# An extra, unused gather by GpSimd ahead of the expert loop of a gated attention and mixture-of-experts block

## What was changed

GpSimd gets a list of the row numbers 0 to 127, one per partition. After its last small operation of the routing, and after the low parts of the first expert's weights are done, it issues an indirect gather of those 128 rows of the input `x` into the first 256 columns of `staging`. Nothing reads what it brings. The first load of weights into that part of `staging` in the second part waits for it as well.

```diff
+        first_rows = sb("first_rows", [P, 1], I32)
...
+        unused_gathered = sem("unused_gathered")
+        first_rows_ready = sem("first_rows_ready")
...
             for p in range(PIECES, E * PIECES):
                 e, k = divmod(p, PIECES)
                 if p == PIECES:
+                    sp.wait_ge(unused_gathered, 16)
                     sp.wait_ge(gathered, 16)
...
             nc.gpsimd.memset(ones[:], 1.0)
+            nc.gpsimd.iota(first_rows[:], [[0, 1]], base=0, channel_multiplier=1).then_inc(first_rows_ready, 1)
...
             pool.wait_ge(onehot_ready, len(PARTS))
             nc.gpsimd.tensor_tensor(out=first_token[:], in0=token_v[:], in1=onehot[:, 0], op=ALU.mult
                                     ).then_inc(first_token_ready, 1)
+            pool.wait_ge(first_rows_ready, 1)
+            pool.wait_ge(w_ready, PIECES)
+            pool.indirect_dma_start(staging[:, 0:D], None, x.rearrange("b s d -> (b s) d"), bass.IndirectOffsetOnAxis(ap=first_rows[:], axis=0),
+                                    bounds_check=N - 1, oob_is_err=False).then_inc(unused_gathered, 16)
```

## What the kernel has to compute

```python
def reference(x, ctx, mask, g_xattn, g_ffn, W1, b1, W2, b2, router_w, router_b, w1, w2):
    # x (4, 1024, 256), ctx (4, 77, 256), mask (1, 1024, 77), w1 (8, 256, 2048), w2 (8, 1024, 256)
    q = proj(layernorm(x))                       # proj: two linear layers, W1 b1, W2 b2
    k = proj(ctx)
    attn = softmax(q @ k.T / sqrt(256) + mask)
    x = x + tanh(g_xattn[0]) * (attn @ ctx)
    h = layernorm(x).reshape(-1, 256)            # 4096 tokens
    route = softmax(h @ router_w + router_b)     # 8 experts
    best, prob = argmax(route, 1), max(route, 1)
    for e in range(8):
        a, g = split(h @ w1[e], 2, axis=1)
        y = silu(a) * g @ w2[e]
        out = where(best == e, y, out)           # each token keeps its best expert's row
    return x + tanh(g_ffn[0]) * (out * prob)
```

## Baseline

| what | value |
|---|---|
| median of 3 runs | 432.47 us (431.55 to 434.52) |
| the profiled execution's own time | 432.94 us |
| its span in the trace | 431.1 us |
| TensorE matmul busy | 407.2 us (94%) |
| GpSimd busy | 240.2 us (56%) |
| VectorE busy | 196.2 us (46%) |
| ScalarE busy | 211.8 us (49%) |
| chain that ended last | TensorE 79%, VectorE 6%, DMA 6%, GpSimd 1% |
| mean granted TensorE clock | 0.972 of full speed |

### One profiled run, no edit

The page is one execution under the profiler, slowest core; times in us unless marked ns, Lnnn a source line. Parts: engine busy times, 40 slices in busy tenths (PEclk is TensorE's granted clock), DMA queues, the critical chain, the costliest instruction groups (busy, mean ns, idle before and its releaser), DMA issues.

```text
span 431.1 us, 10048 instructions
## 1 busy us (share of the span) xinstructions
PE 407.2 (94%) x2508; PEld 353.1 (82%) x2509; DVE 196.2 (46%) x469; ACT 211.8 (49%) x456; POOL 240.2 (56%) x316
## 2 busy tenths in 40 slices
PE   8989985899999999999999999999999999999990
PEld 7778863678888888888888888888888888888880
DVE  2899988734443433333433334343433433343340
ACT  2788642166545655655533556355435654333330
POOL 2587984118845778878732378567723884222321
PEclk9999975999999999999999999999999999999996
DMA  6944245265330444333340033303430000100010
GB/s 200 353 154 137 98 140 109 34 220 199 124 122 24 151 159 159 135 121 122 122 134 24 24 127 122 122 19 128 147 103 29 24 24 24 36 25 16 24 37 11
DMA packets 29851, 44.02 MB, mean 102 GB/s; under 512 B 8377, under 2 KB 25581, under 8 KB 27791
## 3 DMA queue, kind: packets, MB, share of 16 engines
q1 hardware_dynamic: 22015, 34.44, 23.4%
q0 software_dynamic: 3456, 9.11, 6.4%
q10 hardware_dynamic: 4368, 0.34, 0.9%
HBM read 35.44 MB, written 8.83 MB: 103 GB/s over the span
## 4 chain that ended last, share of the span: by engine, by line
PE 79%; DVE 6%; DMA 6%; SPq 3%; issue 2%; ACT 1%; POOL 1%; POOLq 0%; ACTq 0%; DVEq 0%
PE pa L1207 23%; PE pg L1207 23%; PE py L1225 22%; PE ph L1217 7%; SPq L340 3%; DMA staging<-in_L_ffn_w 2%; DVE x_all L826 2%; PE px L1192 2%; DMA residual_rows<-gate 2%; DVE bn L835 2%; PE ps_o L1128 2%; DVE masked L807 1%; DMA x_sorted<-residual_rows,idx_gather 1%; DMA out<-out_tile,idx_now 1%; PE ps_s L1119 0%
## 5 line engine op out<-in xcount | busy, mean ns | idle before, releaser
L523 POOL TENSOR_TENSOR w_lo<-staging,w_hi x84 | 105.7, 1287 | 6.7 <-ACT w_hi L737 4.1
L991 DVE TENSOR_TENSOR ht_lo<-ph,ht_hi 128x512 fp32r<-128x512 f32 x70 | 48.5, 692 | 133.7 <-ACT ht_hi L709 133.7
L709 ACT CAST ht_hi<-ph 128x512 fp32r<-128x512 f32 x70 | 41.1, 588 | 118.8 <-PE ph L1217 85.4
L1225 PE MATMUL py<-w_hi,ht_hi 128*128 x272 | 78.7, 289 | 0.0
L1225 PE MATMUL py<-w_lo,ht_hi 128*128 x272 | 75.9, 279 | 0.0
L1225 PE MATMUL py<-w_hi,ht_lo 128*128 x272 | 75.9, 279 | 0.0
L512 POOL DMA_INDIRECT out<-out_tile,idx_now x34 | 34.7, 1022 | 73.1 <-DVE out_tile L999 72.8
L1207 PE MATMUL pa<-w_hi,xt_hi 128*128 (+1 forms) x140 | 58.3, 416 | 0.4 <-ACT xt_hi L676 0.3
L479 POOL DMA_INDIRECT x_sorted<-residual_rows,idx_now x34 | 35.7, 1050 | 38.8 <-ACT residual L697 21.2
L1207 PE MATMUL pa<-w_lo,xt_hi 128*128 (+1 forms) x140 | 55.6, 397 | 0.0
L1207 PE MATMUL pa<-w_hi,xt_lo 128*128 (+1 forms) x140 | 55.5, 396 | 0.0
(11 more groups left out here) (202 smaller groups left out, 645.3 us busy)
## 6 DMA issues: line engine op xcount, KB each, us to landing
staging<-in_L_ffn_w SPq DMA_DIRECT2D x24, 1024.0 KB, 4.9
residual_rows<-x_all SPq DMA_DIRECT2D x8, 516.0 KB, 4.0
x_all<-in_x SPq DMA_DIRECT2D x8, 512.0 KB, 10.1
x_sorted<-residual_rows,idx_now POOLq DMA_INDIRECT x34, 4.0
out<-out_tile,idx_now POOLq DMA_INDIRECT x34, 2.5
w_in<-in_L_xattn_W SPq DMA_DIRECT2D x2, 256.0 KB, 4.7
ctx_in<-in_ctx SPq DMA_DIRECT2D x1, 308.0 KB
mask_in<-in_fside_1xSxS ACTq DMA_DIRECT2D x1, 308.0 KB, 11.6
```

The costliest lines, as they stand in the source:

```text
L523: lo = nc.gpsimd.tensor_tensor(out=w_lo[:, bass.ds(dst + q * QW, QW)], in0=staging[:, bass.ds(src + q * QW, QW)], in1=w_hi[:, bass.ds(dst ...
L709: nc.scalar.copy(ht_hi[:, j], ph[j][:]).then_inc(hhi_ready[j], 1)
L991: nc.vector.tensor_tensor(out=ht_lo[:, j], in0=ph[j][:], in1=ht_hi[:, j].bitcast(FP32), op=ALU.subtract).then_inc(hlo_ready[j], 1)
L1225: last = mm(into[:, 0:D], ht[:, j, c * P:(c + 1) * P], w[:, bass.ds(slot + (DC * PW + (j * HC + c) * D), D)], start=j == 0 and n == 0, sto ...
```

## Timing with the edit

Run time stayed within half a per cent, up by 0.37%.

| what | before | after |
|---|---|---|
| median | 432.35 us (20 runs, 430.23 to 434.52) | 433.55 us (20 runs, 431.68 to 436.11) |
| ratio to before | | 1.0037, 95% interval 1.0019 to 1.0055 |
| the profiled execution's own time, and its span | 432.94 us, 431.1 us | 434.89 us, 433.1 us |
| mean granted TensorE clock | 0.972 | 0.972 |

The change makes the kernel slower by about 0.4%. The two medians lie 1.2 us apart; the ratio, by which this text goes, gives 0.0037 x 432.35 = 1.6 us, with an interval of 0.8 to 2.4 us.

What follows compares the result with a forecast made beforehand. The prediction took TensorE, 94% busy, to bound the kernel. A 0.62 us gain on the first gather, against 0.1 to 0.3 us of gate delay, made 0 to 0.6 us less, likeliest 0.4: 432.1 us, between 431.0 and 433.5 us.

Steps and rivals of the forecast that it cites:

- TensorE bounds the kernel: Whole kernel: TensorE is 94% busy and hardly waits from the first expert tile on.
- the change acts only ahead of the loop: Just ahead of the expert loop: the change acts where TensorE waits for the first gathered rows; no size for the loop.
- the loop passes on unchanged what it starts with: Expert loop: what the stretch ahead gains or loses should carry through to the end almost whole.
- the first gather is long because it is the first: GpSimd ahead of the loop: if a first use explains 1.62 against 1.00 us, the unused gather pays it, saving 0.62 us.
- its excess: First gather on GpSimd: 1.62 us where the second takes 1.00 us, so 0.62 us to gain.
- the rival: Beside the first gather: VectorE's 0.50 us 16-bit comparison from 80.70 us may slow it; then nothing is gained; no chance given.
- its packets delay the gate's landing by 0.1 to 0.3 us: Gate store ahead of the loop: 128 KB more moved meanwhile delays its landing by 0.1 to 0.3 us of 7.22 us.
- the loop starts from the landing: Start of the expert loop: it follows the landing of the first gathered rows, so a gain there carries through almost whole.

## Looking back

### Why the prediction was wrong

It forecast no change or a gain of up to 0.6 us, likeliest 432.1 us, with 431.0 to 433.5 us as its range. Measured: 433.55 us against 432.35 us, slower by a ratio of 1.0037 (1.0019 to 1.0055), which is 1.6 us.

- **That TensorE bounds the kernel: right.** It sets the pace from the first expert tile to the last, in all traces.
- **The step that failed: that the change acts only ahead of the loop, and that the loop passes on unchanged what it starts with.** The sum had terms for the first gather and for the gate's store, and none for the loop. But the change also allocates a list, and this moved the loop's operands by 32 bytes. The loop's period went from 9.493 us to 9.534 us; over 33 periods that is 1.35 us, the main cause of the slower time. With the list allocated and nothing else of the change the period was 9.533 us. With the gather and all its waits, but the list behind all other buffers, it was 9.493 us. In the runs the list alone was 0.9 to 1.6 us slower than the kernel before at a like granted clock, and the gather alone 0 to 0.25 us. Moving the stationary operands of the down products by 32 bytes (with `hidden` and `silu`, which lie behind them), in a kernel without a gather, made it 9.567 us and the kernel slower by a ratio of 1.0071 (1.0046 to 1.0095). The Trainium skill ("SBUF — State Buffer", Operand start alignment) lets an fp32 operand start at any multiple of 4 bytes; all starts here are multiples of 32, and with one legal set of them the 24 down products took 2.95 us instead of 2.88 us, 2.4% more. The Trainium skill ("TensorE: Matmul & The Clock Gate", LDWEIGHTS) gives the time of a weight load by its number of columns. The columns are the same here, and the median weight load of a down product went from 188 to 192 ns; the measurement decides.
- **That the first gather is long because it is the first: borne out.** The prediction put its excess at 0.62 us and named VectorE's 16-bit comparison as the rival. With an unused gather ahead, the first real one took 0.99 us, and 1.05 us with the buffers in their old places. In the traces without it, the first took 1.62, 1.42, 1.38, 1.55 and 1.54 us. The rival falls: the comparison ran beside the 0.99 us gather too.
- **That its packets delay the gate's landing by 0.1 to 0.3 us: not shown.** From issue to landing, the slowest store of the gates took 6.4 and 8.1 us in the two traces with the extra gather, and 7.2, 8.0, 7.4, 7.8 and 7.3 us in the five without it. These spread more than the term.
- **That the loop starts from the landing, so that the gain carries through almost whole: failed too.** It left out what TensorE itself does there. In the changed kernel's trace ScalarE had the rows 0.56 us earlier, but TensorE was still at six products whose result nothing uses, and began the first tile's transposes 0.74 us after the rows were normalized. In the kernel before it waited for the rows by some 0.25 us only, so no more than that could be gained. On the other side the index lists, and with them those six products, came 0.38 us later, behind a fall of the granted clock at 56 to 60 us that lies ahead of the extra gather. So the loop began at 86.19 us against 86.12 us. In the other four traces without the extra gather TensorE's wait, worked out in the same way, is 0.3 to 1.3 us: how much an earlier landing is worth changes with the execution.
- **Not foreseen: 0.81 us saved at the end.** The wait for the last scatter but one fell from 2.39 to 1.59 us. In all five traces without the extra gather that wait is 2.3 us or more, with a packet of an instruction queue in the last microseconds; in both traces with it the wait is 1.6 us, without such a packet. That the longer program of GpSimd has its last code fetched earlier fits, but wasn't tested.

What stays open: the period (+1.35 us), the first gather (-0.25 us in the kernel before, as estimated above) and the end (-0.81 us) add up to some +0.3 us, and the runs show +1.6 us (0.8 to 2.4). Part of the difference may be the granted clock: the clocks of the 20 runs before are not on record, and against the runs of the kernel before that were made with the experiments, the median span after the change is 0.1, 0.3 and 0.85 us longer at a like clock (0.98 or more, between, 0.970 or less). One gather landed late in the profiled execution and cost 1.18 us; none of the other traces has such a tile, and how often it comes is unknown. With the gather alone the 0.81 us saved at the end don't show in the time either: its ratio was 1.0015 (0.9981 to 1.0049), and at a like clock it was 0 to 0.25 us slower. What takes them back, or whether the spread of the runs hides them, isn't shown. Open too is the rule that makes one place better than another: neither 32 nor 64 bytes of shift gave back the rate of before. Nor is it shown whether TensorE's own reads are slower at the new places, or whether other engines' accesses to the moved buffers get in their way: `hidden` and `silu`, which other engines use in the loop, moved along with the operands of the down products.

### What to carry to other kernels

Before you credit or blame a new instruction, allocate its buffers without it: a list of 4 bytes per partition, put in the middle of the allocations, was worth 1.35 us here, more than anything that the gather could bring. Allocate additions behind the buffers of the hot loop, and compare the loop's period in the two traces; it holds to some 0.01 us where the time of a run spreads over several. Bringing an engine's input earlier helps only by the time that the engine waits for it: here 0.25 us of a gain of 0.56 us. And compare runs at a like granted clock where the term looked for is small.

### What the runs showed of the hardware

- TensorE's rate in this loop changed with the places of buffers in SBUF. A shift of some or all of those behind the weights by 32 or 64 bytes changed the period of a tile by -0.007 to +0.074 us out of 9.493 us, nearly the same in every tile, with the same products at full granted clock.
- The mean granted clock of the execution went with more time than any term here. In the 20 runs after the change the five at 0.98 or more have a median span of 430.0 us, and the seven at 0.970 or less one of 433.4 us.
- The first indirect DMA that GpSimd ran took 1.30 to 1.62 us on it, in all seven traces, whether it was the unused one or the first real one; the others ahead of the loop took 0.99 to 1.05 us.
- The Trainium skill ("Perfetto Trace Analysis", DMA Instruction — SWDGE (GPSIMD)) says that such a row ends when the last descriptor is written, and not when the data are there. The trace with the extra gather and all buffers in their old places agrees in this: the row of the first real gather lasts 1.05 us, and its data had landed 2.85 us after its start.
